# Second expert matrix of a block moved into the next block, behind the first matrix and half a shared piece

### What is the reference?

```python
# x: 8192 x 2048; 32 experts, 8 chosen per token (2 of 4 groups first)
x_lat  = x @ fc1_w.T                                  # 2048 -> 1024
h      = relu2(einsum('tl,eil->eti', x_lat, w1))      # per expert 1024 x 1024
h      = h * cw.T[:, :, None]                         # weight of the token for the expert
y_lat  = einsum('eti,eli->tl', h, w2)                 # per expert 1024 x 1024
routed = y_lat @ fc2_w.T                              # 1024 -> 2048
shared = relu2(x @ shared_up_w.T) @ shared_down_w.T   # 2048 -> 4096 -> 2048
out    = layernorm(x + shared + routed)
```

### What was edited?

TensorE runs m2(l-1) in block l, after m1(l), the transposes of the next rows and the first half piece, and before h_transp(l). m2 of the last block runs in the first piece behind the stage, between its halves. ScalarE's copies of m2's result move along: m2_out(l-1) stands ahead of h_out(l). On GpSimd, w2 of block l+1 is asked for in block l, after w1 of block l+2, and the send of block l-1 follows it. The instructions, their number, the buffers and the transfers are the same.

```diff
--- before.py
+++ after.py
@@ -637,11 +637,14 @@
             if l + 1 < NS:
                 rows_in(l + 1)
             piece(PIECES0 + l, 0)
+            if l >= 1:
+                m2(l - 1)
             h_transp(l)
             piece(PIECES0 + l, 1)
-            m2(l)
         for p in range(PIECES0 + NS, NPIECE):
             piece(p, 0)
+            if p == PIECES0 + NS:
+                m2(NS - 1)
             piece(p, 1)
 
         for tt in range(NQT):
@@ -845,10 +848,12 @@
             m1_out(l)
             if l + 1 < NS:
                 x_out(l + 1)
+            if l >= 1:
+                m2_out(l - 1)
             h_out(l)
             if (PIECES0 + l) % 16 < 8:
                 up_out(PIECES0 + l)
-            m2_out(l)
+        m2_out(NS - 1)
         for p in range(PIECES0 + NS, NPIECE):
             if p % 16 < 8:
                 up_out(p)
@@ -1320,8 +1325,6 @@
         load_rows(3)
         load_w2(1)
         for l in range(NS):
-            if l >= 1:
-                send(l - 1)
             p = PIECES0 + l - 1
             if l >= 1 and p % 2 == 1 and (p + 5) // 2 < NPIECE // 2:
                 piece_done(g, p)
@@ -1332,8 +1335,11 @@
             if l + 2 < NS:
                 produced(g, ("m1", l, 1))
                 load_w1(l + 2)
-                produced(g, ("m2", l, 1))
-                load_w2(l + 2)
+            if l >= 1:
+                if l + 1 < NS:
+                    produced(g, ("m2", l - 1, 1))
+                    load_w2(l + 1)
+                send(l - 1)
         send(NS - 1)
         for p in range(PIECES0 + NS - 1, NPIECE):
             if p % 2 == 1 and (p + 5) // 2 < NPIECE // 2:
```

### Where does the old version spend its time?

How to read it: one execution, slowest core, us unless ns; L and a number is a source line. 1 busy time by engine, 2 the same in 40 slices (tenths; PEclk the granted TensorE clock), 3 DMA queues, 4 the chain that set the end, 5 groups by cost and what they waited for, 6 DMA issues and landing times.

```text
span 2356.4 us, 30911 instructions; the slowest of 8 cores (2203.7 to 2356.4 us)
## 1 busy us (share of the span) xinstructions
PE 1892.1 (80%) x10408; PEld 925.3 (39%) x10408; DVE 543.9 (23%) x1242; ACT 852.6 (36%) x1458; POOL 666.3 (28%) x738
## 2 busy tenths in 40 slices
PE   5879897999967878888788788787887888787176
PEld 2535454466433334333333334333343433343033
DVE  0334444343571012001100110011001100022584
ACT  0435453043203434443344334443443334342025
POOL 2101100000104434444444344344444444330000
PEclk9989997999998989999999999999999999899598
DMA  9899997899436484785786685875857686859963
GB/s 153 156 166 120 122 121 102 123 119 138 87 79 112 97 174 91 170 183 129 174 205 136 126 179 112 180 171 116 186 115 144 144 183 133 154 131 207 312 232 126
DMA packets 111605, 347.93 MB, mean 148 GB/s; under 512 B 51032, under 2 KB 54488, under 8 KB 90464
## 3 DMA queue, kind: packets, MB, share of 16 engines
q0 software_dynamic: 96992, 292.30, 67.3%
q1 hardware_dynamic: 14464, 53.66, 6.4%
HBM read 972.08 MB, written 93.85 MB: 452 GB/s over the span
## 4 chain that ended last, share of the span: by engine, by line
PE 46%; DMA 27%; ACT 7%; issue 6%; another core or an unknown queue 6%; DVE 4%; POOL 1%; SPq 1%; ACTq 0%; DVEq 0%; POOLq 0%
PE pB L629 14%; DMA w2s<-w,widx 12%; PE pA L607 9%; DMA wkh<-wk 6%; PE pA L454 5%; DMA w1s<-w,widx 3%; ACT hT L841 3%; PE pC L527 3%; PE pA L356 2%; PE pC L513 2%; DMA yt<-yr 2%; PE pT L617 2%; PE pA L496 2%; DMA x0b<-xkv 2%
## 5 line engine op out<-in xcount | busy, mean ns | idle before, releaser
L629 PE MATMUL pB<-w2s,hT 128*128 128x512 bf16 x1520 | 394.5, 419 | 182.2 <-ACT hT L841 135.8
L888 DVE TENSOR_TENSOR acc<-acc,pC 128x512 f32<-128x512 f32 x256 | 171.6, 686 | 1302.3 <-PE pC L527 1197.1
L607 PE MATMUL pA<-w1s,xT 128*128 128x512 bf16 x1520 | 356.3, 389 | 40.8 <-DMA w1s<-w,widx 39.4
L1265 POOL DMA_INDIRECT w2s<-w,widx x190 | 187.8, 989 | 678.2 <-PE pB L629 586.7
L527 PE MATMUL pC<-ring,interb 128*128 128x512 bf16 x1024 | 250.8, 385 | 123.4 <-DVE acc L888 112.9
L629 PEld LDWEIGHTS pB<-w2s,hT 128*128 128x128 bf16 x1520 | 154.5, 106 | 421.8 <-issue 294.1
L607 PEld LDWEIGHTS pA<-w1s,xT 128*128 128x128 bf16 x1520 | 150.8, 100 | 232.7 <-issue 64.0
L825 ACT ACTIVATE ysb<-pB 128x512 f32<-128x512 f32 x190 | 113.4, 597 | 347.7 <-PE pB L629 345.3
L513 PE MATMUL pC<-x1b,ring 128*128 128x512 bf16 x1024 | 238.1, 380 | 0.0
L841 ACT ACTIVATE hT<-pT 128x1024 bf16<-128x1024 bf16 x95 | 97.3, 1024 | 252.3 <-remote 187.5
L527 PEld LDWEIGHTS pC<-ring,interb 128*128 128x128 bf16 x1024 | 92.9, 98 | 238.7 <-issue 157.4
(11 more groups left out here) (211 smaller groups left out, 1910.6 us busy)
## 6 DMA issues: line engine op xcount, KB each, us to landing
w1b<-w POOLq DMA_DIRECT2D x32, 1024.0 KB, 36.9
yt<-yr SPq DMA_DIRECT2D x64, 512.0 KB, 8.5
ring<-up POOLq DMA_DIRECT2D x32, 512.0 KB
ring<-dn POOLq DMA_DIRECT2D x32, 512.0 KB
wqh<-wq POOLq DMA_DIRECT2D x16, 512.0 KB, 19.6
acc<-xo SPq DMA_DIRECT2D x1, 8192.0 KB, 71.1
wop<-wo POOLq DMA_DIRECT2D x4, 2048.0 KB, 22.3
y<-acc SPq DMA_DIRECT2D x8, 1024.0 KB, 3.9
```

Source lines behind the costliest of these rows:

```text
L607: ins = t.matmul(pwin(b), xT[l % 2][:, k * 128:(k + 1) * 128], w1s[c][:, k * 1024 + wi * 512:k * 1024 + wi * 512 + 512], start=(k == 0), s ...
L629: ins = t.matmul(pwin(b), hT[:, k * 128:(k + 1) * 128], w2s[c][:, k * 1024 + wi * 512:k * 1024 + wi * 512 + 512], start=(k == 0), stop=(k ...
L888: v.tensor_tensor(acc[:, o:o + 512], acc[:, o:o + 512], pwin(b), ALU.add).then_inc(done[b], 1)
L1265: g.indirect_dma_start(out=out, out_offset=None, in_=table, in_offset=bass.IndirectOffsetOnAxis(ap=idx[:, l:l + 1], axis=0), bounds_check= ...
```

### What were the times without the change?

| | |
|---|---|
| median of 3 runs | 2354.55 us (2331.17 to 2377.72) |
| profiled execution | 2358.09 us; span of its slowest core (5) 2356.4 |
| spans of cores 0 to 3 | 2210.2, 2206.4, 2203.7, 2211.7 us |
| spans of cores 4 to 7 | 2231.9, 2356.4, 2224.9, 2314.2 us |
| TensorE busy, core 5 | 1892.1 us (80%) |
| ScalarE, VectorE, GpSimd busy | 36%, 23%, 28% |
| granted clock, core 5 and core 0 | 0.936, 0.937 |

### What did the forecast say?

Core 5 bounds the kernel, by waits above its expert stage's 1069 us TensorE floor. 719.1 ahead, 1153 stage (1069 + 61 loads + 23 clock) and 232 + 2 behind give 2106; + 1.7 - 3.5 + 10 gives 2115 us, range 2065 to 2245.

### What happened to the run time?

The kernel now needs 8.1% less time.

Ten runs of the changed kernel have a median of 2152.32 us (2142.08 to 2300.72), ten of the kernel before 2394.18 (2331.17 to 2694.75). The ratio is **0.919**, with an interval of 0.914 to 0.924: faster, by 8%. 2152 is inside the range (2065 to 2245), 37 above the forecast of 2115. The profiled execution took 2145.4 us.

A forecast was written before the change was run, and what follows sets the result against it.

The forecast's parts named there:

- Which core, and why: Core 5 sets the time, 2356.4 us against core 0's 2210.2; its expert stage is longer, with late TensorE signals for hT.
- The wait for hT: w2's matmuls on core 5: cover grows from 1.73 to 7.36 us, so all 135.8 us of waits go.
- The down pieces: Down matmuls in core 5's stage: cover between halves grows from 0.45 to 3.90 us, so 34.5 us of waits go.
- The eviction ahead of h's transposes: First matrix's squares, needed by h's transposes: cover grows from 2.18 to 5.63 us; no wait before or after.
- ScalarE's order: Second matrix's two copies stand ahead of hT's copy: price nothing; without cover, 114 us.
- GpSimd's queue: w1 is issued about 0.7 to 1.4 us after the first matrix, instead of 2.6 us after its slot is free.
- The clock: TensorE's slower matmuls behind waits cost 0.37 us per us of wait: 23 us for 61 of waits.
- The expert loads: TensorE's waits for w1 and w2 in the stage: 61 us, between 36 and 87, against core 0's 152.6 before.
- The sum: Core 5: 719.1 ahead of the stage, 1153 for it, 232 + 2 behind it, 2106 us; 2115 after corrections.
- Rival 1: Expert loads go on waiting as DMA fills, and the stage ends like core 0's 1278.7: 2230 us; chance 0.20.
- Rival 2: Late signals find another wait on core 5: 2232 us if half return, chance 0.10; 2348 if all, 0.05.
- Rival 3: TensorE's granted clock falls in dense stretches and the kernel gets slower, past 2402 us; chance 0.04.

The follow-up runs named there:

- 4 and 12 split: Kernel before, with the shared piece split into 4 and 12 matmuls instead of 8 and 8; ratio to the kernel before 0.990 (0.981 to 0.998).
- runs without the ring: Changed kernel without the loads of the shared expert's weights from unit 12 on, later pieces reusing old weights; 2061.13 us.

### Why was the prediction right, and which term was too small?

By its own steps:

- *Which core, and why.* Right. Core 5 came down to the others, by the waits for hT and the down pieces, and the pair of runs without loads shows that this gain needs nothing of the loads. All eight spans lie within 36 us, not within some 20.
- *The wait for hT: all 135.8 us go.* The number is right, 0 now; the reason is so only in part, and that was luck. The step took the lateness ahead of hT to stay as it was (up to 5.8 us) and to be covered. It left: hT's copy is over 1 us late in 5 blocks of 95 instead of 77, and xT's in 60 instead of 1. That xT had 7.36 us of cover, the same as before, was no part of the reasoning. That cover does work where the lateness stays is shown by the down pieces and by the 4 and 12 split.
- *The down pieces: 34.5 go.* Right, 0.1 now. *The eviction ahead of h's transposes*: no new wait. *ScalarE's order at nothing*: right, 2152 against 2147 when turned round. The lateness stands at xT in that run too (73 blocks of core 5 over 1 us, 4 for hT), so it is not the copies ahead of hT that hide it.
- *GpSimd's queue: w1 out 0.7 to 1.4 us behind the first matrix.* Right: 0.76 and 1.01 for the two w1 of the pair shown (the second against 1112.81 + 3.45 = 1116.27, by the chain).
- *The clock at 0.37 us for each us of wait.* Right: core 5 has 1105.7 - 1069 = 36.7 us for 98.4 of idle time (81.9 + 16.3 + 0.2), 0.37.
- *The expert loads: 61 us.* **Too small.** The waits are 80.9 on core 0 and 90.9 on core 5. The step that failed is "by the pair's ratio core 0's 152.6 us become 36", and with it the 12.3 us for a load, both from one pair. Block by block core 0's 152.6 were 43.8 in single changes and the first load, and 108.9 in ten pairs. The single changes went to 1.1, as worked out ("no wait"). The ten pairs went to 79.8, a factor of 0.73, where I had 0.23 (0.57 at the slower price). The pair that I had worked through is the one that came out best: 3.4 us now, for 2.8 forecast, while the others wait 4.2 to 10.8. Two stretches of core 0, the four loads of that pair and of the one shown above (columns as in the earlier trace rows):

```profile
786.00:837.60 51.60, 48.26 (x263) 23.14 (x261) 9.02 (x14) 24.26 (x36) 26.56 (x28) 0.97 1.01 208
1105.80:1163.10 57.30, 48.18 (x263) 22.98 (x261) 0.00 (x0) 27.80 (x42) 26.85 (x28) 0.94 1.01 191
```

  In both the DMA engines are full (1.01); they move 10.8 MB in 51.6 us and 11.2 MB in 57.3, at 208 and 191 GB/s. A load takes 12.9 us in the one and 14.3 in the other. By the prediction's own count a pair at 14.3 is late by 0.75 + 57.3 - 47.2 = 10.9 us, and the pair has 9.3 of waits and 1.5 of slower matmuls behind the longest. For this pair the counting held and the price per load did not. That the rest of the queue's traffic is part of the price is shown by the runs without the ring and with bf16 results; why the rate itself is 208 here and 191 there (the other seven cores load at the same time) was not tried.
- *The sum.* Core 5: 705.3 + 1202.6 + 229.2 = 2137.1 against 2106: 14 less ahead of the stage, where nothing was changed (luck: without it the forecast would be off by 51), 50 more in it, 5 less behind it. Of the 50, 37 are waits (98 of idle time for 61), 14 clock (37 for 23). Core 4 lies another 6.6 above core 5, where I had added 10 for the spread.
- *Rival 1 (loads go on waiting, 2230)* was partly there: half of core 0's load waits stayed. *Rival 2 (another wait)* did not come with this change; it did with the 4 and 12 split, and a little on core 7 with w1 asked for late. *Rival 3 (clock)* did not come. In the stretch of the earlier trace rows cores 1 and 2 have TensorE busy 42.00 and 41.22 of 42 us at a granted clock of 1.00 as well, so all four cores of the die were dense there. In the changed kernel without loads TensorE hardly pauses on any core. From 1000 to 1400 us, cores 0 and 1, and cores 2 and 3 read like core 1:

```profile
1000.00:1400.00 400.00, 397.63 (x2231) 198.67 (x2275) 53.80 (x79) 210.78 (x318) 225.92 (x233) 1.00 0.29 68
...
1000.00:1400.00 400.00, 400.00 (x2276) 198.70 (x2275) 53.60 (x78) 211.38 (x318) 225.18 (x232) 1.00 0.31 73
```

  Four cores of a die are dense for 400 us at a granted clock of 1.00, the 2.4 GHz level. The Trainium skill (TensorE: Matmul & The Clock Gate, Part 1: The HAM clock gate) puts a die at 13/16 of its clock in this state; the measurement decides, and in these executions that rule did not hold.

### What carries over to other kernels?

When one core is slower than others with the same program, look for its longest chain between engines that has little other work behind it, and move the consumer until every such place has more cover than the longest lateness in the waits. Count the cover at every place, not only at the one that waits today: the lateness can move with the order, as it did here from hT to xT, and an edit that takes cover from one place to give it to another is paid for there, as the 4 and 12 split shows. A slot that comes free earlier helps only if the queue that refills it asks for the load right then. And price a burst of loads by several bursts, not by one, and with all that stands in the queue between them: a queue that is full turns each us per load into four us of lateness at the end of a series of four.

### What did the runs show of the hardware?

- TensorE's signals to other engines can arrive some 2 to 6 us late, in single cases later (11.9 us of idle time ahead of xT's copy on core 7 with w1 asked for late). On core 5 of the kernel before, the idle time ahead of hT's copy was up to 5.8 us; on core 0 the same copy follows its transposes at once.
- It happens on some cores only, and which ones differs between chips: 5 and 7 most of all on one chip, 1, 2 and 3 on another. Which signal it is depends on the order: the one behind h's transposes in the kernel before, the one behind the rows' transposes in the changed one. It is gone when GpSimd does not issue the expert gathers (2027.5 us, with 9.2 us of remote waits left on all cores together), and is there in full when they are issued and move nothing (212.9 us ahead of hT's copy on core 5). The mechanism is open.
- Dense matmuls on four cores of a die ran at a granted clock of 1.00 for 400 us.
